# Flamingo decoder, four layers: part of layer 0's weight casts and layer 1's first bias additions placed in layer 0's expert stage

### Which function is being tuned?

```python
x = x + tanh(g_xattn[l]) * xattn_l(layernorm(x), ctx, ctx, ...)   # 16 heads of 8
x = x + tanh(g_ffn[l])   * ffn_l(layernorm(x), ...)

# layer 0's experts: one shared and seven routed (top 2), hidden width 512
def swiglu(flat, gate_w, up_w, down_w):
    return silu(flat @ gate_w.T) * (flat @ up_w.T) @ down_w.T
out = swiglu(flat, shared...) + sum_e combine[:, e:e+1] * swiglu(flat, routed[e]...)

# layer 1's attention adds biases to its scores before the softmax
scores = scores + attn_mask + spatial_bias + directional_bias      # the last two are the same array
```

### What does the change do?

Half of the grains, 8 to 15, leave the attention: one is cast in every fourth unit of the experts, at units 8 to 36. The four bias additions wait for units 42, 46, 50 and 54. The second half's norm is made behind the silu of unit 1 instead of unit 0, its transpose is issued in unit 3 instead of 2, the router's logits one unit later, and in unit 4 the down matmuls of unit 2 stand ahead of the gate and up matmuls.

```diff
-TURN_AT = 2
+TURN_AT = 3
+CAST_AT = range(8, 40, 4)
+BIAS_AT = range(42, 58, 4)
...
-SPLIT_AT = [[range(2 * p, 2 * p + 2) for p in range(TILES)],
+SPLIT_AT = [[range(p, p + 1) for p in range(TILES)],
...
                 powers(2 * l + 1, 1)
                 if l == 0:
-                    for p in range(4):
+                    for n, u in enumerate(CAST_AT):
+                        low_grain(TILES + n)
+                    for p, u in enumerate(BIAS_AT):
+                        pool.wait_ge(s["hh_done"], u)
                         add_bias(p)
...
-                    if l == 0 and u == 0:
+                    if l == 0 and u in CAST_AT:
+                        high_grain(TILES + CAST_AT.index(u))
+                    if l == 0 and u == 1:
                         normalise_tokens(2 * l + 1, 1)
...
+                    if l == 0 and u == TURN_AT + 1:
+                        slice_out(u - 2)
                     if 1 <= u < UNITS[l]:
                         slice_in(l, u)
...
-                    if l == 0 and u == 4:
+                    if l == 0 and u == TURN_AT + 2:
                         logits(l)
-                    if u >= 2:
+                    if u >= 2 and (l or u != TURN_AT + 1):
                         slice_out(u - 2)
...
-                    if u == 0 and l == 0:
+                    if u == 1 and l == 0:
                         centre_tokens(2 * l + 1, 1)
```

More of the change, by code:

```diff
@@ L62 @@
             [range(0)] * TILES]
-assert [n for layer in SPLIT_AT for r in layer for n in r] == list(range(len(GRAINS)))
+assert [n for r in SPLIT_AT[0] for n in r] + [TILES + i for i in range(len(CAST_AT))] == list(range(GRAIN_AT[1]))
+assert [n for layer in SPLIT_AT[1:] for r in layer for n in r] == list(range(GRAIN_AT[1], len(GRAINS)))
 def unit(l, u):
```

### Where does the old version spend its time?

The page is one execution under the profiler, slowest core; times in us unless marked ns, Lnnn a source line. Parts: engine busy times, 40 slices in busy tenths (PEclk is TensorE's granted clock), DMA queues, the critical chain, the costliest instruction groups (busy, mean ns, idle before and its releaser), DMA issues.

```text
span 566.2 us, 12676 instructions
## 1 busy us (share of the span) xinstructions
PE 446.3 (79%) x4784; PEld 291.5 (51%) x4784; DVE 376.5 (66%) x908; ACT 316.4 (56%) x599; POOL 154.4 (27%) x130
## 2 busy tenths in 40 slices
PE   2758867899999998688677687984767869827997
PEld 0425634566666655356344354662434437613896
DVE  4845574977777777796667575667695667778333
ACT  4468964556655546756563458874624465623442
POOL 5528861000000000571043446660324420000000
PEclk9879997999999998999898989997979898957899
DMA  6317700000330000341071502520716000000001
GB/s 216 114 31 206 261 7 0 2 2 1 41 111 2 2 1 1 126 123 29 4 178 21 139 2 80 167 69 1 171 19 149 4 1 2 2 1 1 2 2 38
DMA packets 16773, 32.97 MB, mean 58 GB/s; under 512 B 2805, under 2 KB 5382, under 8 KB 16714
## 3 DMA queue, kind: packets, MB, share of 16 engines
q1 hardware_dynamic: 16714, 32.16, 20.9%
HBM read 29.40 MB, written 0.66 MB: 53 GB/s over the span
## 4 chain that ended last, share of the span: by engine, by line
PE 21%; DVE 13%; ACT 8%; issue 4%; DMA 3%; POOL 1%; SPq 0%; DVEq 0%; ACTq 0%; POOLq 0%
PE bank L766 2%; DVE work L1549 2%; DMA CB<-comb_scratch 2%; DVE work L1555 2%; PE bank L767 2%; PE bank L768 2%; PE bank L894 2%; PE bank L877 2%; PE bank L1075 2%; PE bank L1160 2%; PE bank L850 1%; ACT XN L545 1%; PE bank L1146 1%; ACT work L600 1%; DMA comb_scratch<-combT 1%
## 5 line engine op out<-in xcount | busy, mean ns | idle before, releaser
L671 ACT ACTIVATE work<-work 128x512 f16<-128x512 f32 x100 | 62.3, 623 | 32.0 <-DVE work L1555 31.0
L415 POOL TENSOR_TENSOR rstd<-veps,expo 128x4 f32<-128x4 f32 x16 | 16.6, 1037 | 212.1 <-DVE veps L1289 212.1
L454 POOL TENSOR_TENSOR work<-work 128x512 f16<-128x512 f32 x36 | 44.3, 1230 | 96.9 <-ACT work L671 82.4
L1546 DVE TENSOR_TENSOR work<-bank,work 128x512 f32<-128x512 f32 x64 | 44.1, 689 | 37.9 <-PE bank L768 26.4
L665 ACT ACTIVATE work<-bank 128x512 f32<-128x512 f32 x64 | 38.1, 596 | 54.2 <-PE bank L768 54.1
L766 PE MATMUL bank<-WA,work 128*128 128x128 f16 x288 | 52.6, 221 | 8.4 <-DVE work L1563 8.4
L767 PE MATMUL bank<-WA,work 128*128 128x128 f16 x288 | 52.5, 220 | 0.0
L768 PE MATMUL bank<-WA,work 128*128 128x128 f16 x288 | 52.5, 220 | 0.0
L443 POOL TENSOR_TENSOR WA<-stage,WA 128x768 f16<-128x768 f32 (+1 forms) x27 | 44.8, 1657 | 26.2 <-ACT WA L578 24.9
L766 PE MATMUL bank<-xT,WA 128*128 128x512 f16 x128 | 49.8, 389 | 2.6 <-issue 2.6
L767 PE MATMUL bank<-xT,WA 128*128 128x512 f16 x128 | 49.8, 389 | 0.0
(11 more groups left out here) (223 smaller groups left out, 1162.0 us busy)
## 6 DMA issues: line engine op xcount, KB each, us to landing
stage<-in_ffn_w SPq DMA_DIRECT2D x34, 384.0 KB, 3.6
CB<-comb_scratch SPq DMA_DIRECT2D x16, 384.0 KB, 7.7
CB<-in_fside SPq DMA_DIRECT2D x8, 512.0 KB, 5.0
KM<-KT SPq DMA_DIRECT2D x64, 32.0 KB
CB<-comb_scratch SPq DMA_DIRECT2D x8, 256.0 KB, 4.3
WB<-in_attn_w SPq DMA_DIRECT2D x1, 576.0 KB, 5.7
X<-in_x SPq DMA_DIRECT2D x1, 512.0 KB, 4.1
WB<-in_ctxT SPq DMA_DIRECT2D x1, 512.0 KB, 5.7
```

The lines of the kernel that those rows point to most:

```text
L454: pool.tensor_tensor(hl[:, u % 4, :], h32[u % 2], hh[:, u % 4, :], ALU.subtract).then_inc(s["hl_done"], 1)
L671: act.activation(hh[:, v % 4, :], h32[v % 2], ACT.Copy).then_inc(s["hh_done"], 1)
L1546: tt(h32[u % 2], bank[2 + u % 2][:, :], gated[u % 2], ALU.mult).then_inc(s["h32_done"], 1)
```

### How fast was the old version?

| what | value |
| --- | --- |
| median of 3 runs | 566.55 us (564.4 to 567.86) |
| the profiled execution | 567.98 us, its span 566.2 us |
| busy: PE, DVE, ACT, POOL | 79%, 66%, 56%, 27% of the span |
| GpSimd's casts of layer 0's 16 grains | from 38.93 to 71.2 us |
| GpSimd's four bias additions | from 76.40 to 86.70 us |
| first gate matmul of the experts (unit 0) | 73.6 us |
| ScalarE's silu of units 0, 1, 2, 3 | at 74.62, 78.10, 79.10, 83.38 us |
| first gate matmul of unit 4 | 87.95 us |
| products of units on VectorE from 110 to 180 us | 34 |

### Did it help?

The edit cost 0.53% of the run time.

The kernel after takes 565.76 us (median; 562.99 to 568.09) beside 564.21 us for the kernel before (559.96 to 567.86). The ratio is 1.0053, with a 95% interval from 1.0027 to 1.0078: slower by 1.5 to 4.4 us, where 561 us, a faster kernel, were forecast. The two medians themselves lie 1.55 us apart, at the lower end of that interval. The profiled execution of after took 563.84 us, its span 562.1 us; that of before lies at the upper end of its kernel's runs, so the two spans stand in the opposite order to the medians.

A forecast was written before the change was run, and what follows sets the result against it. ScalarE was taken to limit the attention, VectorE's chain the experts' start, and TensorE, without idle time, the later experts. Gains of 4 and 7 us minus 6 us gave 5 to 6 us less: 561 us, range 553 to 568.

The forecast's parts named there:

- That later additions would hold a `rest`: Later experts: four additions, released with a `rest`, may each hold it, costing TensorE 1 to 1.7 us, 5 to 6 together.
- That the casts would fit into VectorE's room: Later experts: eight GpSimd casts overlap the next `rest`'s start by perhaps half a microsecond, which VectorE's room takes up.
- The gain in the attention: Layer 0's attention: eight casts leave, 6.9 us of ScalarE's work; with TensorE close behind, about 4 us saved.
- as the prediction feared: Slower case: TensorE caps the attention's gain, 8 us come back against 17 lost, 575 us; slower by over 1% 0.09.
- The gain at the experts' start: Biases gone and second silu early: unit 4 about 5 us sooner, kept clock some 2 us, 7 us together.
- a recovered clock: Experts' start, TensorE's clock 0.69 of full speed from 85 to 90 us: keeping it gives back some 2 us.

The follow-up runs named there:

- the third trace of before: The kernel before, no edit, profiled a third time: 565.97 us.
- all five changed kernels: After (565.76 us); after with additions cut to a sixteenth (555.47), released by a `rest`'s end (559.05), or back at the experts' start (561.33); new order alone (559.87).

### Why was the prediction wrong?

The prediction was 561 us, a gain of 4 us in the attention and 7 us at the experts' start against a loss of 6 us in the later experts. The kernel became slower, by a ratio of 1.0053 (1.0027 to 1.0078). The forecast was counted from 566.55 us, the median of three runs; twelve runs give 564.21 us.

**The main cause** is the four bias additions on GpSimd, placed in units 42 to 54 of layer 0's experts. Each is released by ScalarE's f16 copy of a unit's product, which also releases VectorE's `rest` of that unit, the low f16 part of the product. The addition starts 0.06 us ahead of the `rest`, and the `rest` lasts 2.83 us instead of 0.68. TensorE needs that `rest` almost at once for its down matmuls, and loses 2.07 us each time: 8.3 us between units 40 and 59 (45.62 us against 37.34 before). With the same additions cut to a sixteenth of their data the stretch took 37.49 us and the kernel 555.47 us, 0.9877 of before. With the additions whole but released by the end of a `rest`, each cost 0.73 us and the kernel took 559.05 us, 0.9936 of before. So it isn't GpSimd's work as such that costs, but where it falls: about two thirds of the loss go when it no longer stands in front of a `rest`, and what is left is a shorter hold of the next one (1.50 us).

**That later additions would hold a `rest`** was foreseen, with 1 to 1.7 us each. The mechanism was right and the size too small: the term of 5 to 6 us measured 8.3 us.

**That the casts would fit into VectorE's room** was the step that failed. Each of the eight weight casts was taken to start just behind a `rest`, to overlap the next one's start by half a microsecond and to cost nothing. A 77% busy VectorE (23.05 of 30 us) has room in the sum, but TensorE takes each `rest` soon after it is made. In before its first down matmul starts 0.42 us behind the end of the `rest` in most units from 160 to 205 us and 0.15 us behind it in every fourth. Where the first cast was put it is 0.09 us:

```profile
103.98 0.68 DVE L1563 TENSOR_TENSOR work<-work 128x512 f16<-128x512 f32 x1
104.75 0.22 PE L766 MATMUL bank<-WA,work 128*128 128x128 f16 x1
```

The waits from 160 to 205 us show it too, before (who waited for whom: us in all, times, longest):

```profile
PEld bank L766 <- DVE work L1563: 1.4, 6, 0.2
```

and after:

```profile
PEld bank L774 <- DVE work L1573: 11.1, 9, 2.1
```

Already before, with GpSimd idle, TensorE's weight load waited for a `rest` six times. The first cast started 0.33 us ahead of a `rest` and held it to 1.86 us; the second did the same, and unit 8 to unit 24 grew by 2.4 us, twice the 1.18 us of such a hold. With the additions back at the experts' start and the casts left in the later units, the second cast began a little earlier:

```profile
105.08 1.64 POOL L448 TENSOR_TENSOR WA<-stage,WA 128x768 f16<-128x768 f32 x1 [8.11 <-ACT WA L585]
105.76 1.52 DVE L1574 TENSOR_TENSOR work<-work 128x512 f16<-128x512 f32 x1
```

There the `rest` is 0.84 us longer, and so is the step from one silu to the next (3.15 us, in before 2.31). Units 24 to 32 grew by 0.75 us, and GpSimd's hold isn't the only cause of that: ScalarE's half of a cast also stands ahead of a silu,

```profile
127.08 0.83 ACT L584 ACTIVATE WA<-stage 128x768 f16<-128x768 f32 x1
127.82 0.59 ACT L671 ACTIVATE work<-bank 128x512 f32<-128x512 f32 x1
```

which comes 3.35 us behind the one before it instead of 2.61. How the 0.75 us divide isn't shown. The four casts that held a `rest` by about 0.2 us cost nothing. Together the casts cost 3.0 us, where none was counted.

**The gain in the attention** was put at 4 us. Between the two kernels that have the new order and the additions at the experts' start, one with all casts in the attention and one with half of them moved, it was 2.65 us (36.90 to 34.25 us). TensorE became the limit, busy 9.56 of 10 us, as the prediction feared. With the casts' loss in the experts, their move ends at nothing.

**The gain at the experts' start**, 7 us, was about right: from unit 0 to 8 the kernel after takes 18.22 us, before 26.99, 26.46 and 24.44 us in its three traced executions. The new order alone, with casts and additions where they had been, brought it to 21.11 us, and the absence of the additions to 18.22. The clock's part of it depends on the execution: in the third trace of before the stretch was 2.6 us shorter than in the first, with a briefer fall.

**The sum** by the traces, from the first softmax instruction to unit 59: against the third trace of before 2.0 us gained in the attention, 6.2 at the start, 11.3 lost, so 3.1 us slower. The forecast was 5.5 us less (4 + 7 - 5.5). Of the 8.6 us between the two, the casts' cost in the experts makes 3.0, the additions 2.8 (8.3 instead of 5.5), the attention 2.0 (2.0 instead of 4) and the start 0.8 (6.2 instead of 7). Against the first trace, on which the prediction rested, the same loss meets a gain of 11.8 us, and after is 0.5 us faster. That execution (567.98 us) was slower than every run of its kernel (559.96 to 567.86 us), and a forecast from it credits the change with a recovered clock that other executions of before may not have lost to the same degree. The third trace had lost less of it; what the untraced ones lost isn't shown.

The Trainium skill's page "SBUF — State Buffer", section "Who interferes with whom", says that a VectorE instruction with two SBUF inputs contends with a GpSimd instruction that reads SBUF, that the port pair they share is an exclusive lock for which the order of issue decides who blocks, and that an instruction with at most one SBUF input, outside the two-port modes, doesn't contend. The traces agree: `rest`, with both inputs in SBUF and started 0.06 us behind the addition, ends 0.54 us behind its end, and `product`, with one input in PSUM, takes its usual 0.68 us in the midst of an addition. As 0.54 us is less than the 0.68 us of a `rest` alone, by these records not all of the `rest` waited for that end.

What stays open: from unit 59 to the end the traced executions of before took 358.5 to 359.4 us and that of after 355.9 us, in code that is the same. 1.5 us of it is layer 3's clock (below). Ahead of the first softmax instruction they differ too (36.97 to 37.76 us against 36.06), as do the other changed kernels (36.01 to 37.93 us). With these parts the traced execution of after is the shorter one in all, 562.1 us against 564.3 to 566.2, although its kernel is the slower by the runs. How often such differences occur in executions without a trace isn't known, so 3.1 us is the account of the stretch that the change touches, and that it equals the ratio's 3 us may be partly chance.

### What carries over to other kernels?

An idle engine is not free to use when it shares something with an engine on the chain: ask at which instruction of the other engine the new work will start, not whether that engine has room on average. Release such work by the end of the instruction that it would hold, not by the event that releases both, and keep its pieces shorter than the gap: here the same four additions cost 8.3 us in front of a `rest` and 2.9 us behind one. And look at more than one execution before a clock's fall is counted as a gain.

### What was not expected?

The same 304 matmuls of layer 3's attention, between two GpSimd instructions of the norms, took 24.35 us at a granted clock of 0.86 in all three traces of before, and 22.84 or 22.85 us at 1.00 in the traces of all five changed kernels, whose code there is the same. Busy time of this stretch (PE, weight loads, VectorE, ScalarE, GpSimd, then the clock) in the third trace of before:

```profile
460.46:484.81 24.35, 22.49 (x304) 16.21 (x304) 15.71 (x43) 16.69 (x30) 1.01 (x2) 0.86 0.01 2
```

and in the kernel with the new order alone:

```profile
453.75:476.59 22.84, 19.51 (x304) 14.50 (x304) 15.71 (x43) 16.68 (x30) 1.01 (x1) 1.00 0.01 3
```

Of the clock's two levels, 1.2 and 2.4 GHz, the lower was granted throughout 466 to 470 us (0.50). VectorE, ScalarE and GpSimd are busy for the same time in both. Why the fall comes in one kernel's traces and not in the others' isn't shown. The Trainium skill's page "TensorE: Matmul & The Clock Gate", section "What's actually happening", says that the number of matmuls at the low clock when a kernel starts differs from run to run of that kernel. Here such a difference shows in mid-kernel, at the experts' start (0.63 from 90 to 95 us in the first trace of before, 1.00 there in the third), while in layer 3 the traces of before show the same fall three times.
